# Gate columns computed inside the expert's products of a cross-attention and feed-forward kernel, in two parts over PSUM banks

## The chip, the cores and the metric

The kernel runs on one core of one Trainium2 chip. The metric is the device time of one execution in microseconds (us). Before the change the median of three runs is 202.86 us (202.62 to 203.35).

## The reference

Four batches, each with 512 tokens of 512 features. First a cross attention whose queries and keys come from ctx, then a feed-forward block with one shared path and one expert path scaled by a gate:

```python
# attention: query and key from ctx (512 x 256), 128 wide
attention = softmax(query @ key.T)                      # 512 x 512
x = x + einsum('bln,bmn->blm', layernorm(x), attention)
y = layernorm(x)
logits = einsum('bsd,ed->bse', y, W_gate)               # 8 experts
routing_weights, _ = top_k(logits, 2)
rw = softmax(routing_weights)
shared_out = relu(y @ W_up.T) @ W_down.T
x = x + shared_out + sum(rw) * (y @ W_expert)
```

## The kernel before

Every operand of TensorE is split into a high and a low part in fp16, and a product over four contraction tiles k is 12 matmuls: high by high, high by low, low by high (`product`, L277 to L282). PSUM has eight banks of 512 fp32 columns: `low(t)` is bank t, `high(t)` is bank 4 + t, t being a row tile of 128 tokens.

The engines run lists written out by hand, tied by semaphores. TensorE goes for each batch b through mix (attention by x, into low(t)), energies of the next batch (into the high banks), expert of tiles 0 to 2 (into low(t)), gates of all four tiles, up (four tiles f, into high(f)), expert of tile 3 and down (into high(t), once relu_low has read all of them) (L519 to L556). In the gates a tile takes eight matmuls of 16 or 8 columns into its own part of big[3], which is low(3) (L436 to L452); the expert of tile 3 uses the same bank and so waits for `logits_ready`. In batch 0 the gates are issued in two groups, behind expert tiles 1 and 2.

VectorE computes `residual(b, t)` (x2 from mix, with statistics; L805), `y_low` (L824), which together with ScalarE's `norm` (L629) and GpSimd's `power2` (L999) gives y_hl. SyncE turns it into yT by a transposing DMA, a tile each (`turn_y`, L232). Then come on VectorE the maxima of the next batch's energies, in batch 0 `weight_low` of wup (L829), attn_low, the gate (`gate_top`, `gate_route`, L835 to L856), and in turn `relu_low` (hT_lo, L867), `statistics1` of the next batch, `add_expert` (base, L858) and `finish` (L872). ScalarE does the high parts: norm, exps, wup_hi (L659), attn_high, wdown_hi, relu_high (L647), shift_x2, xT_high. GpSimd scales and splits the expert's weights (L1009 to L1017), the gate's (L1038) and wdown's, and makes xT_lo (L990).

`wexp` and `wgate` come in one load, all expert columns of a partition first and the gate's columns behind them (L76 to L80).

Of the kernel before, what the change touches and what calls it, by code (L numbers as in the profile page):

```python
# [5 lines left out]
ALU = mybir.AluOpType  # L6
# [5 lines left out]
P = 128  # L12
# [5 lines left out]
def build(nc, x, xT, ctxT, WqkbT, WupT, WdownT, Wexpg, out):  # L18
# [5 lines left out]
    E = Wexpg.shape[1] // KT - D  # L24
# [14 lines left out]
    with es:  # L39
# [35 lines left out]
        wgate_hl = sb("wgate_hl", [P, KT, 2, E], PART)  # L75
        wexpg = sb("wexpg", [P, KT * (D + E)])  # L76
        wexp = wexpg[:, 0:KT * D].rearrange("p (k d) -> p k d", k=KT)
        wgate = wexpg[:, KT * D:KT * (D + E)].rearrange("p (k e) -> p k e", k=KT)
        wexp_hi = sb("wexp_hi", [P, KT, D], PART)
        wexp_lo = sb("wexp_lo", [P, KT, D], PART)  # L80
# [27 lines left out]
        logits = sb("logits", [P, B, LT, E])  # L108
# [19 lines left out]
        wgate_scaled, wgate_hi_ready, wgate_split = sem("wgate_scaled"), sem("wgate_hi_ready"), sem("wgate_split")  # L128
# [62 lines left out]
        gate_bank = big[3]  # L191
# [16 lines left out]
        def _(sp):  # L208
# [43 lines left out]
            sp.dma_start(wexpg[:], Wexpg).then_inc(wexp_in, 16)  # L252
# [23 lines left out]
        def _(pe):  # L276
# [130 lines left out]
            def mix(b, tiles):  # L407
                pe.wait_ge(attnT_in, b * KT * 16)
                pe.wait_ge(xT_split, b * 2 + 2)
                for t in tiles:  # L410
                    pe.wait_ge(base_ready, (b - 1) * LT + t + 1)
                    mix_product(t, slice(0, D)).then_inc(mix_ready, 1)

            def expert(b, tiles):
                for t in tiles:
                    pe.wait_ge(yT_in[t], (b + 1) * 16)
                    pe.wait_ge(x2_ready, b * LT + t + 1)
                    if b == 0 and t < 2:

                        pe.wait_ge(qk_split, 5 + t)  # L420
                    if t == LT - 1:
                        pe.wait_ge(logits_ready, b + 1)
                    rows = slice(t * P, t * P + P)
                    if b == 0 and t == 0:

                        for k in range(KT):
                            pe.matmul(low(t)[:], yT[:, KT + k, rows], wexp_hi[:, k, :], start=(k == 0), stop=False)
                            pe.matmul(low(t)[:], yT[:, k, rows], wexp_hi[:, k, :], start=False, stop=False)
                            pe.wait_ge(wexp_split, k + 1)
                            mm = pe.matmul(low(t)[:], yT[:, k, rows], wexp_lo[:, k, :], start=False, stop=(k == KT - 1))  # L430
                        mm.then_inc(expert_ready, 1)
                        continue
                    product(low(t)[:], lambda k: yT[:, k, rows], lambda k: yT[:, KT + k, rows],
                            lambda k: wexp_hi[:, k, :], lambda k: wexp_lo[:, k, :], KT).then_inc(expert_ready, 1)

            def gates(b, tiles):  # L436
                if b == 0:
                    pe.wait_ge(wgate_split, 1)
                pe.wait_ge(x2_ready, b * LT + LT)

                if tiles[-1] == LT - 1:
                    pe.wait_ge(yT_in[LT - 1], (b + 1) * 16)
                for t in tiles:
                    rows = slice(t * P, t * P + P)
                    g = gate_bank[:, t * 2 * E:(t + 1) * 2 * E]
                    for k in range(KT):
                        pe.matmul(g, yT[:, k, rows], wgate_hl[:, k, :, :].rearrange("p a e -> p (a e)"),
                                  start=(k == 0), stop=False)
                        mm = pe.matmul(g[:, 0:E], yT[:, KT + k, rows], wgate_hl[:, k, 0, :],
                                       start=False, stop=(k == KT - 1))  # L450
                if tiles[-1] == LT - 1:
                    mm.then_inc(gate_ready, 1)  # L452

            def up(b):

                for f in range(KT):
# [5 lines left out]
                    if b == 0 and f == 0:  # L462

                        pe.wait_ge(wup_hi_ready, 1)
                        for k in range(KT):
                            pe.matmul(high(f)[:], wup_hi[:, k, rows], yT[:, k, :], start=(k == 0), stop=False)
                            pe.matmul(high(f)[:], wup_hi[:, k, rows], yT[:, KT + k, :], start=False, stop=False)
                        for k in range(KT):
                            pe.wait_ge(wup_split, k + 1)
                            mm = pe.matmul(high(f)[:], wup_lo[:, k, rows], yT[:, k, :], start=False, stop=(k == KT - 1))  # L470
                        mm.then_inc(up_ready, 1)
                        continue
# [3 lines left out]
            def down(b, tiles):  # L476
                if b == 0:
                    pe.wait_ge(wdown_split, KT)
                pe.wait_ge(hT_split, b * KT + KT)
                for t in tiles:  # L480
                    rows = slice(t * P, t * P + P)
                    for cols, to in down_parts(b, t):

                        if to is low(0):
                            pe.wait_ge(base_ready, b * LT + 1)
                        elif to is low(1):
                            pe.wait_ge(base_ready, b * LT + 2)
# [44 lines left out]
            expert(0, (0, 1))  # L532
            gates(0, (0, 1))
            expert(0, (2,))
            gates(0, (2, 3))
            up(0)
            expert(0, (3,))
            down(0, (0, 1, 2, 3))
            for b in (1, 2):
# [3 lines left out]
                gates(b, range(LT))  # L543
                up(b)
# [8 lines left out]
            gates(3, range(LT))  # L553
            up(3)
# [4 lines left out]
        def _(act):  # L559
# [133 lines left out]
            weight_scale(wexp_in, wgate, wgate_scaled)  # L693
            ctx_high(3)
            norm(0, 0)
            weight_round(wgate_scaled, 1, wgate_hl[:, :, 0, :], wgate, wgate_hi_ready)
# [6 lines left out]
            for b in range(B):  # L703
# [23 lines left out]
                relu_high(b, 2)  # L727
                if b + 1 < B:
                    xT_high(b + 1)
                relu_high(b, 3)  # L730

        @block.vector
        def _(dve):
# [101 lines left out]
            def gate_top(b):  # L835
                dve.wait_ge(gate_ready, b + 1)
                nc.vector.tensor_reduce(logits[:, b, :, :], gate_bank[:, 0:LT * 2 * E].rearrange("p (t a e) -> p t e a", t=LT, a=2),
                                        AX.X, ALU.add).then_inc(logits_ready, 1)
                dve.wait_ge(logits_ready, b + 1)
                for t in range(LT):  # L840
                    nc.vector.max(top[:, b, t, :], logits[:, b, t, :]).then_inc(top_ready, 1)
# [16 lines left out]
            def add_expert(b, t):  # L858
# [3 lines left out]
                if b >= 1:  # L862
                    dve.wait_ge(out_stored[t], b * 16)
                nc.vector.scalar_tensor_tensor(out=base[:, t, :], in0=low(t)[:], scalar=route[:, b, t:t + 1], in1=x2[:, t, :],  # L864
                                               op0=ALU.mult, op1=ALU.add).then_inc(base_ready, 1)
# [48 lines left out]
            qk_low(3)  # L914
            residual(0, 3)
            y_low(0, 2)
            for b in range(B):
# [27 lines left out]
                if b + 1 < B:  # L945
                    statistics1(b + 1, (0, 1))
                relu_low(b, 1)
                if b + 1 < B:
                    statistics1(b + 1, (2, 3))
                add_expert(b, 0)  # L950
                relu_low(b, 2)
                add_expert(b, 1)
# [134 lines left out]
```

## Time and profile before

| | us |
|---|---|
| median of three runs | 202.86 |
| the profiled execution | 203.18 |
| its span, first to last instruction | 201.4 |
| TensorE busy | 196.8 (98%) |
| VectorE busy | 129.7 (64%) |
| ScalarE busy | 88.8 (44%) |
| GpSimd busy | 63.4 (31%) |

The rows further down come from the same profiled execution. Matmuls are pipelined: the duration in a row of TensorE reaches over the start of the next ones, so the cost of one is read from the distance between starts. In rows of VectorE and ScalarE, too, an instruction can begin some tens of ns before the one ahead has ended.

### The profile page before, as it was taken

To read this page: it belongs to the slowest core of one execution; us is meant where nothing else is said; L and a number is where in the kernel's file an instruction comes from. 1 tells how busy PE (TensorE), PEld (TensorE's weight loads), DVE (VectorE), ACT (ScalarE), POOL (GpSimd) and SP (SyncE) were. 2 spreads that over 40 slices of the span, in tenths; PEclk is the share of its full clock that TensorE was granted. 3 is DMA by queue.
4 is the path that set the end of the run, shared out by engine and by line. 5 is a ranking of instruction groups with operands and counts; after the bars stand their busy time and mean duration, and the time that the engine had idled before them with its cause. 6 is when DMAs were issued, how large, how long until landed. Compare 5 with 4: busy or idle time off the path is not lost.

```text
span 201.4 us, 3057 instructions
## 1 busy us (share of the span) xinstructions
PE 196.8 (98%) x1135; PEld 96.6 (48%) x1135; DVE 129.7 (64%) x304; ACT 88.8 (44%) x149; POOL 63.4 (31%) x66
## 2 busy tenths in 40 slices
PE   7999999999989999999999999999999999999995
PEld 2449674444434444454444444454444444544444
DVE  2578999889962368868852459778845692136323
ACT  4589966869800043767600053757600541054000
POOL 1399987854960031200550032100640330000000
PEclk9999999999999999999999999999999999999999
DMA  6997885478535205588043205777011147000033
GB/s 226 327 419 262 229 369 106 86 228 108 103 111 202 104 3 104 103 254 164 5 168 145 104 0 107 129 245 149 2 44 63 24 82 184 27 0 0 0 107 104
DMA packets 36735, 26.17 MB, mean 130 GB/s; under 512 B 32240, under 2 KB 32624, under 8 KB 35440
## 3 DMA queue, kind: packets, MB, share of 16 engines
q1 hardware_dynamic: 36720, 25.98, 45.9%
q8 instruction: 9, 0.15, 0.3%
q14 instruction: 6, 0.05, 0.1%
HBM read 13.91 MB, written 4.19 MB: 90 GB/s over the span
## 4 chain that ended last, share of the span: by engine, by line
PE 76%; DVE 11%; ACT 5%; DMA 3%; POOL 1%; issue 1%; SPq 1%; ACTq 0%; DVEq 0%
PE big L279 23%; PE big L281 23%; PE big L280 23%; DMA ctx_sb<-in_ctxT 2%; PE big L335 2%; DVE wup_lo L832 1%; DMA wqkb<-in_WqkbT 1%; DVE hT_lo L869 1%; DVE y_hl L826 1%; DVE stats L793 1%; DVE base L864 1%; ACT attn L619 1%; DVE row_max L750 1%; ACT wdown_hi L663 1%; PE big L285 1%
## 5 line engine op out<-in xcount | busy, mean ns | idle before, releaser
L625 ACT ACTIVATE x<-x,neg_mean 128x512 f32<-128x512 f32 x16 | 11.6, 722 | 60.7 <-DVE neg_mean L821 60.7
L1002 POOL TENSOR_TENSOR rstd<-var,minus_half 128x1 f32<-128x1 f32 x16 | 13.1, 819 | 55.4 <-DVE neg_mean L821 55.4
L990 POOL TENSOR_TENSOR xT_lo<-xT_sb,xT_hi 128x1024 f16<-128x1024 f32 x8 | 16.9, 2130 | 32.8 <-ACT xT_hi L573 32.8
L876 DVE SCALAR_TENSOR_TENSOR base<-big,base 128x512 f32<-128x512 f32 (+2 forms) x18 | 11.4, 632 | 23.8 <-PE big L281 23.8
L279 PE MATMUL big<-wdown_hi,hT_hi 128*128 128x512 f16 (+2 forms) x72 | 25.2, 355 | 0.8 <-DVE hT_lo L869 0.8
L280 PE MATMUL big<-attnT,xT_hi 128*128 128x512 f16 (+2 forms) x84 | 26.0, 321 | 0.0
L281 PE MATMUL big<-attnT,xT_lo 128*128 128x512 f16 (+2 forms) x84 | 26.0, 321 | 0.0
L279 PE MATMUL big<-attnT,xT_hi 128*128 128x512 f16 (+2 forms) x84 | 25.9, 321 | 0.0
L280 PE MATMUL big<-wdown_lo,hT_hi 128*128 128x512 f16 (+2 forms) x72 | 25.2, 355 | 0.0
L281 PE MATMUL big<-wdown_hi,hT_lo 128*128 128x512 f16 (+2 forms) x72 | 25.2, 355 | 0.0
L279 PE MATMUL big<-wexp_hi,yT 128*128 128x512 f16 x60 | 22.8, 379 | 0.0
L280 PE MATMUL big<-wexp_lo,yT 128*128 128x512 f16 x60 | 22.7, 379 | 0.0
L281 PE MATMUL big<-wexp_hi,yT 128*128 128x512 f16 x60 | 22.7, 379 | 0.0
L281 PE MATMUL big<-yT,wup_lo 128*128 128x512 f16 x60 | 22.7, 379 | 0.0
L280 PE MATMUL big<-yT,wup_hi 128*128 128x512 f16 x60 | 22.7, 379 | 0.0
L279 PE MATMUL big<-yT,wup_hi 128*128 128x512 f16 x60 | 22.7, 379 | 0.0
L812 DVE SCALAR_TENSOR_TENSOR x<-big,rstd,x_sb 128x512 f32<-128x512 f32 x16 | 11.9, 746 | 7.4 <-PE big L281 7.4
L826 DVE SCALAR_TENSOR_TENSOR y_hl<-x,rstd,y_hl 128x512 f16<-128x512 f32 x16 | 12.0, 751 | 6.0 <-ACT y_hl L633 6.0
L869 DVE SCALAR_TENSOR_TENSOR hT_lo<-big,hT_hi 128x512 f16<-128x512 f32 x16 | 11.0, 687 | 7.3 <-ACT hT_hi L651 7.2
L633 ACT ACTIVATE y_hl<-x,rstd 128x512 f16<-128x512 f32 x16 | 11.6, 723 | 4.1 <-POOL rstd L1002 3.9
L651 ACT ACTIVATE hT_hi<-big 128x512 f16<-128x512 f32 x16 | 9.5, 593 | 8.3 <-PE big L281 8.1
L864 DVE SCALAR_TENSOR_TENSOR base<-big,route,x 128x512 f32<-128x512 f32 x16 | 11.5, 741 | 1.3 <-PE big L281 1.3
(139 smaller groups left out, 340.8 us busy)
## 6 DMA issues: line engine op xcount, KB each, us to landing
x_sb<-in_x SPq DMA_DIRECT2D x4, 1024.0 KB, 5.4
out<-base SPq DMA_DIRECT2D x15, 256.0 KB, 2.5
xT_sb<-in_xT SPq DMA_DIRECT2D x3, 1024.0 KB, 4.9
ctx_sb<-in_ctxT SPq DMA_DIRECT2D x4, 512.0 KB, 4.3
wexpg<-in_Wexpg SPq DMA_DIRECT2D x1, 1040.0 KB, 11.7
xT_sb<-in_xT SPq DMA_DIRECT2D x2, 512.0 KB, 7.3
wup<-in_WupT SPq DMA_DIRECT2D x1, 1024.0 KB, 12.0
wdown<-in_WdownT SPq DMA_DIRECT2D x1, 1024.0 KB, 9.3
```

The source lines that it names most:

```text
L279: pe.matmul(bank_out, lhs_hi(k), rhs_hi(k), start=(k == 0), stop=False)
L280: pe.matmul(bank_out, lhs_hi(k), rhs_lo(k), start=False, stop=False)
L281: mm = pe.matmul(bank_out, lhs_lo(k), rhs_hi(k), start=False, stop=(k == n - 1))
L625: nc.scalar.activation(x2[:, t, :], x2[:, t, :], ACT.Identity, bias=neg_mean2[:, b, t:t + 1]).then_inc(x2_centred, 1)
L633: nc.scalar.mul(y_hl[:, t, 0:D], x2[:, t, :], rstd2[:, b, t:t + 1]).then_inc(y_hi_ready, 1)
L812: nc.vector.scalar_tensor_tensor(out=x2[:, t, :], in0=low(t)[:], scalar=rstd1[:, b, t:t + 1], in1=x_sb[:, t, :], op0=ALU.mult, op1=ALU.add ...
L826: nc.vector.scalar_tensor_tensor(out=y_hl[:, t, D:2 * D], in0=x2[:, t, :], scalar=rstd2[:, b, t:t + 1], in1=y_hl[:, t, 0:D], op0=ALU.mult, ...
L864: nc.vector.scalar_tensor_tensor(out=base[:, t, :], in0=low(t)[:], scalar=route[:, b, t:t + 1], in1=x2[:, t, :], op0=ALU.mult, op1=ALU.add ...
L869: nc.vector.scalar_tensor_tensor(out=hT_lo[:, f, :], in0=high(f)[:], scalar=0.0, in1=hT_hi[:, f, :], op0=ALU.max, op1=ALU.subtract).then_i ...
L876: nc.vector.scalar_tensor_tensor(out=base[:, t, cols], in0=to[:, cols], scalar=1 / W_SCALE**2, in1=base[:, t, cols], op0=ALU.mult, op1=ALU ...
L990: nc.gpsimd.tensor_tensor(xT_lo[:, half, :], xT_sb[:, half, :], xT_hi[:, half, :], ALU.subtract).then_inc(xT_split, 1)
L1002: nc.gpsimd.tensor_tensor(rstd2[:, b, t:t + 1], var2[:, b, t:t + 1], minus_half[:, 0:1], ALU.pow).then_inc(rstd2_ready, 1)
```

## The change

The gate's eight columns now stand ahead of the expert's 512 in one tensor of 520 columns, and for tiles 0 to 2 the gate's logits come out of the expert's products. As a bank holds 512 columns, such a tile's 520 are computed in two parts: the first with the gate's 8 and 264, 272 or 280 expert columns into low(t), the rest of 248, 240 or 232 columns into a free part of low(3), low(0) or low(1). Tile 3 has its own gate product (`gate_last`), the gate's high and low parts side by side, and its expert product is as before but waits for the logits and for `add_expert(b, 0)`, which reads the rest of tile 0 from low(3). The waits of mix and of the last down parts follow the banks by `expert_read`.

In batch 0 the first up tile is computed in two column parts with the gate of tile 3 between them, y_low(0,2) goes ahead of residual(0,3), relu_high(0,3) ahead of xT_high(1), and VectorE takes relu_low and statistics in another order. Down's tile 0 waits for hT by contraction tile. In the later batches add_expert(b, 0) moves ahead of the statistics. Maxima for tiles 0 to 2 are read from PSUM. The gate's own scaling, rounding and subtraction are gone.

```diff
+        wexp = sb("wexp", [P, KT, E + D])
+        wexp_hl = sb("wexp_hl", [P, 2, KT, E + D], PART)
+        wexp_hi, wexp_lo = wexp_hl[:, 0, :, :], wexp_hl[:, 1, :, :]
...
-        gate_bank = big[3]
+        cuts = tuple(D // 2 + E * (t + 1) for t in range(LT - 1))
+        rests = (low(3)[:, 0:D - cuts[0]], low(0)[:, E + cuts[0]:], low(1)[:, E + cuts[1]:])
+        gate_pair = low(3)[:, D - cuts[0]:D - cuts[0] + 2 * E]
+        def expert_read(t):
+            return (2, 3, 3, 4)[t]
...
             def mix(b, tiles):
-                    pe.wait_ge(base_ready, (b - 1) * LT + t + 1)
+                    pe.wait_ge(base_ready, (b - 1) * LT + expert_read(t))
...
             def expert(b, tiles):
                     if t == LT - 1:
                         pe.wait_ge(logits_ready, b + 1)
+                        pe.wait_ge(base_ready, b * LT + 1)
+                        product(low(t)[:], lambda k: yT[:, k, rows], lambda k: yT[:, KT + k, rows],
+                                lambda k: wexp_hi[:, k, E:], lambda k: wexp_lo[:, k, E:], KT).then_inc(expert_ready, 1)
                         continue
+                    n = E + cuts[t]
+                    for k in range(KT):
+                        pe.matmul(low(t)[:, 0:n], yT[:, KT + k, rows], wexp_hi[:, k, 0:n], start=(k == 0), stop=False)
+                        pe.matmul(low(t)[:, 0:n], yT[:, k, rows], wexp_hi[:, k, 0:n], start=False, stop=False)
+                        pe.wait_ge(wexp_split, k + 1)
+                        pe.matmul(low(t)[:, 0:n], yT[:, k, rows], wexp_lo[:, k, 0:n], start=False, stop=(k == KT - 1))
+                    if t == 0:
+                        pe.wait_ge(x2_ready, b * LT + LT)
+                    product(rests[t], lambda k: yT[:, k, rows], lambda k: yT[:, KT + k, rows],
+                            lambda k: wexp_hi[:, k, n:], lambda k: wexp_lo[:, k, n:], KT).then_inc(expert_ready, 1)
+            def gate_last(b):
+                pe.wait_ge(yT_in[LT - 1], (b + 1) * 16)
+                pe.wait_ge(x2_ready, b * LT + LT)
+                rows = slice((LT - 1) * P, L)
+                for k in range(KT):
+                    pe.matmul(gate_pair.rearrange("p (a e) -> p a e", a=2), yT[:, k, rows], wexp_hl[:, :, k, 0:E],
+                              start=(k == 0), stop=False)
+                    mm = pe.matmul(gate_pair[:, 0:E], yT[:, KT + k, rows], wexp_hi[:, k, 0:E],
+                                   start=False, stop=(k == KT - 1))
+                mm.then_inc(gate_ready, 1)
+            def up_first():
+                pe.wait_ge(exp_ready, KT + 1)
+                pe.wait_ge(wup_hi_ready, 1)
+                for cols in (slice(0, (LT - 1) * P), slice((LT - 1) * P, L)):
+                    to = high(0)[:, cols]
+                    if cols.stop == L:
+                        gate_last(0)
+                    for k in range(KT):
+                        pe.matmul(to, wup_hi[:, k, 0:P], yT[:, k, cols], start=(k == 0), stop=False)
+                        pe.matmul(to, wup_hi[:, k, 0:P], yT[:, KT + k, cols], start=False, stop=False)
+                    for k in range(KT):
+                        pe.wait_ge(wup_split, k + 1)
+                        mm = pe.matmul(to, wup_lo[:, k, 0:P], yT[:, k, cols], start=False, stop=(k == KT - 1))
+                mm.then_inc(up_ready, 1)
...
             def down(b, tiles):
-                pe.wait_ge(hT_split, b * KT + KT)
+                    if t == 0:
+                        for k in range(KT):
+                            pe.wait_ge(hT_split, b * KT + k + 1)
+                            pe.matmul(high(0)[:], hT_hi[:, k, rows], wdown_hi[:, k, :], start=(k == 0), stop=False)
...
-            expert(0, (0, 1))
-            gates(0, (0, 1))
-            expert(0, (2,))
-            gates(0, (2, 3))
-            up(0)
+            expert(0, (0, 1, 2))
+            up_first()
+            up(0, (1, 2, 3))
...
-                gates(b, range(LT))
+                gate_last(b)
...
                 relu_high(b, 2)
+                if b == 0:
+                    relu_high(b, 3)
                 if b + 1 < B:
                     xT_high(b + 1)
...
             def gate_top(b):
                 dve.wait_ge(gate_ready, b + 1)
+                dve.wait_ge(expert_ready, b * LT + LT - 1)
+                nc.vector.tensor_reduce(logits[:, b, :], gate_pair.rearrange("p (a e) -> p e a", a=2),
                                         AX.X, ALU.add).then_inc(logits_ready, 1)
+                for t in range(LT - 1):
+                    nc.vector.max(top[:, b, t, :], low(t)[:, 0:E]).then_inc(top_ready, 1)
...
             def add_expert(b, t):
+                parts = ((slice(0, D), low(t)[:]),) if t == LT - 1 else (
+                    (slice(0, cuts[t]), low(t)[:, E:E + cuts[t]]), (slice(cuts[t], D), rests[t]))
...
+            y_low(0, 2)
             residual(0, 3)
-            y_low(0, 2)
...
                 relu_low(b, 0)
+                add_expert(b, 0)
+                if b == 0:
+                    for t in range(LT - 1):
+                        statistics1(1, (t,))
+                        relu_low(0, t + 1)
+                    statistics1(1, (LT - 1,))
+                    for t in range(1, LT - 1):
+                        add_expert(0, t)
```

## Rows read from the trace of the kernel before

**Rows 1.** The view of cores, and the page's busy times by engine.
```profile
core 0: 201.4 us, clock 1.000
...
PE 196.8 (98%) x1135; PEld 96.6 (48%) x1135; DVE 129.7 (64%) x304; ACT 88.8 (44%) x149; POOL 63.4 (31%) x66
```
**Rows 2.** Timeline of TensorE, batch 0: start us, duration us, engine, line, operation.
```profile
33.67 0.38 PE L427 MATMUL big<-wexp_hi,yT 128*128 128x512 f16 x1
...
39.35 0.39 PE L279 MATMUL big<-wexp_hi,yT 128*128 128x512 f16 x1
...
42.10 0.17 PE L447 MATMUL big<-wgate_hl,yT 128*128 128x16 f16 x1
...
45.09 0.38 PE L279 MATMUL big<-yT,wup_hi 128*128 128x512 f16 x1
...
56.44 0.38 PE L279 MATMUL big<-wdown_hi,hT_hi 128*128 128x512 f16 x1 [0.82 <-DVE hT_lo L869]
```
**Rows 3.** Timeline of TensorE, batch 1's first gate to batch 2's first gate.
```profile
87.51 0.17 PE L447 MATMUL big<-wgate_hl,yT 128*128 128x16 f16 x1
...
88.32 0.38 PE L279 MATMUL big<-yT,wup_hi 128*128 128x512 f16 x1
...
132.34 0.17 PE L447 MATMUL big<-wgate_hl,yT 128*128 128x16 f16 x1
```
**Rows 4.** Chain that ended last, batch 0: start us, us, what.
```profile
40.60 2.82 DVE wup_lo L832 x4
```
**Rows 5.** Timeline of TensorE: first and last of 19 and of 7.
```profile
26.20 0.27 PE L279 MATMUL big<-attnT,xT_hi 128*128 128x256 f16 x1
...
28.16 0.27 PE L279 MATMUL big<-attnT,xT_hi 128*128 128x256 f16 x1
...
197.42 0.22 PE L279 MATMUL big<-wdown_hi,hT_hi 128*128 128x128 f16 x1
...
197.75 0.22 PE L279 MATMUL big<-wdown_hi,hT_hi 128*128 128x128 f16 x1
```
**Rows 6.** Groups by line and shape: busy us, mean ns of one, idle before.
```profile
L279 PEld LDWEIGHTS big<-wexp_hi,yT 128*128 128x128 f16 x60 | 5.9, 98 | 7.0
```
**Rows 7.** Timeline of VectorE, batch 1.
```profile
78.55 0.74 DVE L812 SCALAR_TENSOR_TENSOR x<-big,rstd,x_sb 128x512 f32<-128x512 f32 x1
...
91.97 0.68 DVE L869 SCALAR_TENSOR_TENSOR hT_lo<-big,hT_hi 128x512 f16<-128x512 f32 x1
```
**Rows 8.** Timeline of VectorE, batch 0.
```profile
33.64 0.74 DVE L812 SCALAR_TENSOR_TENSOR x<-big,rstd,x_sb 128x512 f32<-128x512 f32 x1
...
35.49 0.74 DVE L826 SCALAR_TENSOR_TENSOR y_hl<-x,rstd,y_hl 128x512 f16<-128x512 f32 x1
...
37.49 0.75 DVE L826 SCALAR_TENSOR_TENSOR y_hl<-x,rstd,y_hl 128x512 f16<-128x512 f32 x1 [0.46 <-ACT y_hl L633]
...
48.67 0.69 DVE L852 SCALAR_TENSOR_TENSOR top_prob<-top_exp,top_inv 128x8 f32<-128x8 f32 x1
```
**Rows 9.** Groups by line and shape, VectorE.
```profile
L876 DVE SCALAR_TENSOR_TENSOR base<-big,base 128x256 f32<-128x256 f32 x1 | 0.4, 424 | 0.6 <-PE big L281 0.6
```
**Rows 10.** Timeline of ScalarE, batch 0.
```profile
32.90 0.72 ACT L633 ACTIVATE y_hl<-x,rstd 128x512 f16<-128x512 f32 x1
...
53.90 0.60 ACT L651 ACTIVATE hT_hi<-big 128x512 f16<-128x512 f32 x1
```
**Rows 11.** Timeline of GpSimd, batch 0.
```profile
32.77 1.15 POOL L1017 TENSOR_TENSOR wexp_lo<-wexpg,wexp_hi 128x512 f16<-128x512 f32 x1
...
48.18 4.52 POOL L1017 TENSOR_TENSOR wdown_lo<-wdown,wdown_hi 128x512 f16<-128x512 f32 x4 [5.03 <-ACT wdown_hi L663]
53.14 4.21 POOL L990 TENSOR_TENSOR xT_lo<-xT_sb,xT_hi 128x1024 f16<-128x1024 f32 x2 [0.44 <-ACT xT_hi L573]
```
**Rows 12.** DMA issues, 29 to 34 and 38 to 43 us: KB, us to landing.
```profile
yT<-y_hl SPq DMA_TRANSPOSE x2, 3.0
...
yT<-y_hl SPq DMA_TRANSPOSE x1, 3.7
```

More of the change, by code:

```diff
@@ L420, in expert @@
                         pe.wait_ge(qk_split, 5 + t)
+                    rows = slice(t * P, t * P + P)
                     if t == LT - 1:
                         pe.wait_ge(logits_ready, b + 1)
[L423 to L431, printed above, removed]
-                        continue
@@ L433, in expert @@
[L433 to L438, printed above, removed]
-                pe.wait_ge(x2_ready, b * LT + LT)
[L441 to L445, printed above, removed]
-                    for k in range(KT):
[L447 to L452, printed above, removed]
@@ L457, in up @@
+            def up(b, tiles):
+                for f in tiles:
                     if b < B - 1:
@@ L461, in up @@
                     rows = slice(f * P, f * P + P)
[L462 to L472, printed above, removed]
                     product(high(f)[:], lambda k: wup_hi[:, k, rows], lambda k: wup_lo[:, k, rows],
@@ L552, in _ @@
             expert(3, (0, 1, 2))
-            gates(3, range(LT))
-            up(3)
+            gate_last(3)
+            up(3, range(KT))
             expert(3, (3,))
@@ L863, in add_expert @@
                     dve.wait_ge(out_stored[t], b * 16)
-                nc.vector.scalar_tensor_tensor(out=base[:, t, :], in0=low(t)[:], scalar=route[:, b, t:t + 1], in1=x2[:, t, :],
-                                               op0=ALU.mult, op1=ALU.add).then_inc(base_ready, 1)
+                parts = ((slice(0, D), low(t)[:]),) if t == LT - 1 else (
+                    (slice(0, cuts[t]), low(t)[:, E:E + cuts[t]]), (slice(cuts[t], D), rests[t]))
+                for cols, at in parts:
+                    ins = nc.vector.scalar_tensor_tensor(out=base[:, t, cols], in0=at, scalar=route[:, b, t:t + 1],
+                                                         in1=x2[:, t, cols], op0=ALU.mult, op1=ALU.add)
+                ins.then_inc(base_ready, 1)
             def relu_low(b, f):
@@ L944, in _ @@
                 relu_low(b, 0)
[L945 to L949, printed above, removed]
[L950 to L954 removed]
+                add_expert(b, 0)
+                if b == 0:
[5 more added lines that the diff above has]
+                        add_expert(0, t)
+                else:
+                    if b + 1 < B:
+                        statistics1(b + 1, (0, 1))
+                    relu_low(b, 1)
+                    if b + 1 < B:
+                        statistics1(b + 1, (2, 3))
+                    relu_low(b, 2)
+                    add_expert(b, 1)
+                    add_expert(b, 2)
+                    relu_low(b, 3)
                 if b + 1 < B:
@@ L1036, in _ @@
             weight_low(wexp_hi_ready, 3, wexp_lo, wexp, wexp_hi, (3,), wexp_split)
-            pool.wait_ge(wgate_hi_ready, 1)
-            nc.gpsimd.tensor_tensor(wgate_hl[:, :, 1, :], wgate, wgate_hl[:, :, 0, :], ALU.subtract).then_inc(wgate_split, 1)
             power2(0, 3)
```

39 lines of the change are left out of this document (14 added, 25 removed).

## The prediction, made before the changed kernel was run

> **What bounds the kernel now.** The kernel runs on one core, so the view of cores only says that TensorE had its full clock, 2.4 GHz, through the whole span [rows 1]. The page gives TensorE 98% of the span as busy, VectorE 64%, ScalarE 44% and GpSimd 31% [rows 1]. A busy share of pipelined matmuls can hide gaps, so I counted them. In the matmul timeline, from 88.32 to 132.34 there lie 204 such products (up 48, expert 12, down 48, mix 48, energies 12, expert 36), so one starts every 44.02 us / 204 = 215.8 ns, with one semaphore wait or more ahead of most tiles [rows 3]. That is also the pitch inside one tile, so there are no gaps. The same count fits 56.44 to 87.51 (144 products) and the two stretches behind. So from 56.44 to the end nothing makes TensorE wait, and only a shorter list of matmuls makes the kernel shorter. Ahead of 56.44, in batch 0, it waits in three places: 0.10 us ahead of expert tile 2 (33.67 + 24 x 0.2158 + 16 x 0.0253 = 39.25, start at 39.35), 0.15 us ahead of gates 2 and 3 (39.35 + 12 x 0.2158 = 41.94, start at 42.10), and 0.99 us ahead of down (45.09 + 48 x 0.2158 = 45.09 + 10.36 = 55.45, start at 56.44), which the profile puts down to hT_lo on VectorE [rows 2]. The chain of waits agrees: behind batch 0 it is nearly all matmuls; within batch 0 it runs over VectorE, and wup_lo is its longest piece from 26 us on [rows 4].
>
> **What a matmul costs.** 18 products of 256 columns take 26.20 to 28.16, 108.9 ns each; six of 128 columns take 0.33 us, 55 ns each; the 32 gate products of 16 and 8 columns take 87.51 to 88.32, 25.3 ns each [rows 3, 5]. The first three lie on one line, columns / 2.4 GHz + 2.3 ns. The smallest sit on a floor of 25 ns.
>
> **Part 1, the gates of tiles 0 to 2 (all batches).** Before, a batch issues 32 gate products [rows 3]. 24 of them go: 24 x 25.3 ns = 0.61 us. The eight of the last tile stay (gate_last, 0.20 us). Their moving operand is now read in two pieces of eight columns from wexp_hl; no row shows that form. Its bounds are 25 ns (the floor of the contiguous form) and 55 ns (a 128-column product); I take 25, since 16 columns lie below the floor, and the far end would cost 16 x 30 ns = 0.5 us over the kernel.
>
> **Part 2, the expert's products in two parts.** Tile 0 becomes 12 products of 272 and 12 of 248 columns, tile 1 280 and 240, tile 2 288 and 232. By the line a pair covers 520 columns: 216.7 + 2 x 2.3 = 221.3 ns against 215.7, 5.6 ns more. Twelve pairs are 0.067 us a tile, three tiles 0.20 us a batch. No row shows these widths; 256 columns is within 32 of each of them, and the 128-column row shows that the 98 ns of a weight load [rows 6] don't set the pitch even at half that width. Where a load did set it, the price is in rival 3. The wait_ge on wexp_split now stands ahead of four products of every tile; before, such a wait on a long-reached value (exp_ready) stands between the last gate product and up, and 87.51 + 32 x 0.0253 = 88.32 leaves no time for it [rows 3], so I take them at nothing.
> Sum of a batch behind the first: -0.61 + 0.20 = -0.41 us, three batches -1.2 us. I take this as a gain in full, as TensorE is never late there. The new waits in these batches are met early. The rest of tile 0 goes to low(3) and waits for residual(b,3): in batch 1 that ends at 79.29, and the rest would start 1.39 us behind 79.74, at 81.1 [rows 7]. Expert tile 3 waits for add_expert(b,0), which now follows relu_low(b,0): in batch 1 that ends at 92.6, add_expert about 0.8 later, against 98 for expert tile 3 [rows 7]. Two halves of add_expert cost VectorE at most 2 x 0.42 us, by the form of 256 columns, instead of one step like the residual's 0.74 [rows 8, 9]; VectorE has idle stretches in each later batch, so this is hidden; without that cover it would be 0.1 us x 3 tiles a batch. The wait of mix and of the last down parts for one more add_expert is met some 10 us before by the same rows.
>
> **Part 3, batch 0, expert.** Tile 0 starts at 33.67 as before. Its first part takes 12 x 115.6 ns, to 35.06. Then it waits for residual(0,3). That stood at 33.64 to 34.38 and now stands behind y_low(0,2), which needs y_hi of ScalarE (end 33.62) and takes 0.66 us of VectorE's time: residual(0,3) ends at 35.04 to 35.1 [rows 8, 10]. Stall 0 to 0.1 us; I take 0. wexp_lo of k=3 ends at 33.92 and is needed at 34.9 [rows 11]. yT of tile 2 is written 1.85 us earlier (y_low at 33.64, not 35.49) and lands 3.0 us behind its issue, so at 37.4, ahead of tile 2 at 38.98 [rows 8, 12]. The three tiles end at 36.33, 38.98 and 41.64.
> In SP's queue the transpose of tile 2 moves up, and that of tile 3, with load_x(1) and the turn of attn behind it, moves back by the 0.66 us that y_low(0,3) is later; the gate's scale, round and subtract leave ScalarE and GpSimd. I take nothing for them: ScalarE's next steps there hang on the load of ctx and on var2, and GpSimd's on var2; if they did count, rival 2 is the case.
>
> **Part 4, batch 0, up.** up_first takes columns 0 to 383 first: 8 x 162.3 ns, to 42.93. Then it needs wup_lo. VectorE's y_low(0,3) hangs on residual(0,3) over variance, GpSimd's power and ScalarE, so it and all behind it slide by 0.66 us; wup_lo ended at 43.42 and ends at 44.08 [rows 4]. So TensorE stands for 0.6 us in all. Behind it lie one product of 384 columns (0.16), gate_last (0.20; yT of tile 3 lands at 38.93 + 3.7 = 42.6 at the latest, in time [rows 12]) and 12 of 128 columns (0.67): the first up tile ends at 45.1 to 45.15, against 45.09 before [rows 2]. The time won on gates in batch 0 goes into this wait. Three up tiles (36 x 215.8) end at 52.9, expert tile 3 at 55.5, where it was 55.45.
>
> **Part 5, batch 0, down.** Expert tile 3 now waits for add_expert(0,0). The gate of batch 0 ended at 48.67 + 0.69, with the sum of route about 49.5; slid by 0.66 it is 50.15, relu_low 0.6 and two halves 0.8: 51.55, 1.4 us ahead of 52.9 [rows 8]. Down tile 0 no longer waits for all of hT_lo but product by product. ScalarE's fourth relu stood behind xT_high and ran at 53.90 to 54.50; it now starts when up tile 3 is there, at about 53.1, and ends at 53.7 [rows 10]. VectorE then has relu_low(0,3) done near 55.25, after three more of its 0.6 us steps of statistics and two relu_low. Down needs the first share at 55.5 and the fourth 9 x 0.216 = 1.9 us later. wdown_lo ended at 52.70 and slides to 53.4 [rows 11]. The wait ahead of down goes: down starts at 55.5, against 56.44. With 0.05 for semaphores that is -0.9 us. What is late next is wup_lo, with its 0.6 us; behind down xT_lo of batch 1, which ended at 57.35, slides by ScalarE's relu and the wait for it, 1.6 us, to about 59; mix needs it at 55.5 + 48 x 0.2158 = 65.9, so it is hidden [rows 11].
>
> **Sum.** -1.2 (batches 1 to 3) - 0.9 (batch 0) = -2.1 us. The span of 201.4 becomes 199.3. The profiled execution took 203.18 us with 1.8 us around its span; it becomes 201.1. It lay 0.3 above the median of the runs, 202.86, so I forecast 200.8 on that scale.
>
> **Rivals.**
> 1. The wait for add_expert(0,0) takes the place of the one removed. The gate of batch 0 is the longest chain on VectorE, and the multiplication for top_prob alone took 0.69 us there for eight columns, beside GpSimd's subtract of 48.18 [rows 8, 11]. Max now reads PSUM, in a form that no row shows. If the route is 2.3 us later than before instead of 0.66, TensorE stands 0.9 us ahead of expert tile 3 and only the 1.2 us of the later batches stay: 201.7. Against it are 1.4 us of slack. Chance 0.15.
> 2. VectorE makes up the 0.66 us, as some steps ahead of wup_lo had waits in them (0.46 us ahead of y_low(0,3)) [rows 8]. Then up ends 0.7 us earlier: 200.1. Against it: that wait was for the very chain that slides. Chance 0.06.
> 3. Slower: weight loads set the pitch of the shorter products. If a product can't start before the load of 98 ns and the floor of 25 ns are over [rows 3, 6], every one takes 123 ns: 144 second parts at 102.3 on average cost 21 ns more, 144 first parts at 119 cost 4 ns more, 3.6 us together, less the 2.1: 204.4. It decides above 2.1 us / 288 = 7.3 ns a product. Against it stand the 55 ns of 128 columns, with the same loads. Chance 0.05.
> The Trainium skill ("TensorE: Matmul & The Clock Gate", Back-to-back issue gap) states for streams of load and matmul pairs about 81 ns at 128 columns and 131 ns at 512; an estimate on a straight line between them makes a split pair about 65 ns dearer than one product, over 9 us for 144 pairs, on the side of this rival. By that rule the trace disagrees: its streams of pairs run at 55 and 215.8 ns [rows 3, 5].
> 4. Nothing measurable: an unseen wait in each later batch eats the 0.4 us (a rest that waits for residual(b,3), 1.8 us of slack) and rival 1 the rest: 202.8. Chance 0.04.
>
> **How the numbers follow.** The forecast has 0.70. The bounds within it: 0.5 us for gate_last's form, 0.1 for the wait in tile 0, 0.3 for the runs: 200.3 to 201.4. To hold 8 in 10 and rivals 1 and 2 in part I give 200.1 to 201.9. 0.3% (0.6 us) is about what a measurement of this kernel can tell from no change. Forecast, rivals 1 and 2 are faster by more: 0.91; rival 4 gives 0.04 within; rival 3 0.05 slower.
>
> **What would show it.** In the profile after: 24 products of an expert tile at 99 to 122 ns a step (steps 1, 2; 123 for all is rival 3); 8 gate products a batch in 0.20 us; no gap ahead of down in batch 0, and start of down near 55.5; a gap of about 0.6 us in up_first, released by wup_lo; no gap ahead of expert tile 3 (one there, released by base, is rival 1); no idle TensorE in batches 1 to 3, with up of batch 1 starting about 1.3 us earlier than 88.32. The prediction is wrong if a gap appears behind batch 0 or if the products of two parts leave the line.

## The result, and the profile after

The changed kernel takes 200.81 us (median of six runs, 200.22 to 201.30), the kernel before 202.78 in the runs beside it: a ratio of 0.9898, 95% interval 0.9881 to 0.9914. The forecast was 200.8 in a range of 200.1 to 201.9. The profiled execution took 201.3 us with a span of 199.5.

The page of the changed kernel, by engine (for [rows 1]):

```profile
span 199.5 us, 3193 instructions
...
PE 195.4 (98%) x1195; PEld 109.1 (55%) x1195; DVE 131.3 (66%) x316; ACT 88.7 (44%) x147; POOL 62.6 (31%) x65
```

TensorE has 60 matmuls more and 1.4 us less busy time. The timeline of TensorE in batch 0 (start us, duration us, line, operation), to lay beside [rows 2]:

```profile
33.91 0.28 PE L438 MATMUL big<-wexp_hl,yT 128*128 128x272 f16 x1
...
35.18 0.28 PE L442 MATMUL big<-wexp_hl,yT 128*128 128x272 f16 x1
35.61 0.28 PE L286 MATMUL big<-wexp_hl,yT 128*128 128x248 f16 x1
...
43.51 1.11 PE L475 MATMUL big<-yT,wup_lo 128*128 128x384 f16 x4
44.46 0.17 PE L455 MATMUL big<-wexp_hl,yT 128*128 128x16 f16 x1
...
45.33 0.38 PE L286 MATMUL big<-yT,wup_hi 128*128 128x512 f16 x1
...
53.10 0.38 PE L286 MATMUL big<-wexp_hl,yT 128*128 128x512 f16 x1
...
55.69 0.38 PE L498 MATMUL big<-wdown_hi,hT_hi 128*128 128x512 f16 x1
```

Two waits are left. One is inside expert tile 0: a product of 272 columns takes 0.116 us, and the next starts 0.43 us behind it, so 0.31 us are a wait, for x2 of tile 3. The other is in the four wup_lo products: they take 0.95 us for 4 x 0.162, so 0.30 us are a wait. Between 45.33 and down nothing is idle: 48 products x 0.2158 are 10.36, and 45.33 + 10.36 is 55.69. The wait ahead of down is gone.

Batch 1 of the changed kernel, beside [rows 3]:

```profile
79.00 0.28 PE L438 MATMUL big<-wexp_hl,yT 128*128 128x272 f16 x1
...
80.39 0.27 PE L286 MATMUL big<-wexp_hl,yT 128*128 128x248 f16 x1
...
81.66 0.28 PE L438 MATMUL big<-wexp_hl,yT 128*128 128x280 f16 x1
...
86.98 0.17 PE L455 MATMUL big<-wexp_hl,yT 128*128 128x16 f16 x1
...
87.18 0.38 PE L286 MATMUL big<-yT,wup_hi 128*128 128x512 f16 x1
```

Twelve products of 272 columns take 1.39 us, twelve of 248 take 1.27, eight of gate_last 0.20. From the first expert product to up it is 8.18 us (79.00 to 87.18), and was 8.58: 36 x 0.2158 for the expert's products and 0.81 for the gates (87.51 to 88.32).

A whole time mixes this with the spread of the first loads: in the executions profiled here the first expert product of batch 0 started anywhere from 32.88 to 33.91 us. So all kernels below are compared by two stretches that are read between starts of matmuls: A, from the first expert product of batch 0 to the first product of down in batch 0, and B, from there to the first product of down in batch 3.

| kernel | ratio to before (95%) | A | B |
|---|---|---|---|
| before | 1 | 22.77 | 131.90 |
| changed | 0.9898 (0.9881 to 0.9914) | 21.78 | 130.73 |
| changed, again (c1) | 0.9893 (0.9876 to 0.9911) | 21.39 | 130.73 |
| e1 before, new order and down by piece | 0.9954 (0.9936 to 0.9971) | 21.69 | 131.91 |
| e9 before, down by piece alone | 0.9949 (0.9931 to 0.9968) | 21.54 | 131.90 |
| e2 changed, old order, down for all | 0.9987 (0.9972 to 1.0002) | 23.41 | 130.73 |
| e10 changed, old order, down by piece | 0.9873 (0.9851 to 0.9896) | 21.66 | 130.73 |
| e7 changed, new order, down for all | 0.9880 (0.9855 to 0.9904) | 21.79 | 130.73 |
| e5 before, gates twice | 1.0116 (1.0096 to 1.0136) | 22.52 | 134.30 |
| e4 changed, up in halves | 0.9919 (0.9899 to 0.9940) | 21.48 | 131.33 |
| e3 changed, residual first | 0.9881 (0.9863 to 0.9900) | 21.21 | 130.73 |
| e8 changed, wup early | 0.9875 (0.9856 to 0.9894) | 21.16 | 130.73 |
| e6 changed, both waits removed | 0.9880 (0.9860 to 0.9900) | 21.16 | 130.73 |
| e11 as e3, maxima ahead of y_low(0,2) | 0.9921 (0.9890 to 0.9951) | 22.26 | 130.73 |

B fell by 1.17 us, 0.39 a batch, and A by 0.99 (1.38 in c1). A and B come from one execution of each kernel. B repeats to 0.01 us; A of the changed kernel was 21.78 once and 21.39 once, so differences in A below some 0.4 us are not told from the spread between executions.

### The profile page after: what moved, and what is told of

Read it like the earlier page. It is cut to its first block, busy times and chain, and to the rows that moved or that the text cites. A ratio compares the mean times of both kernels' runs of the same rounds, so it can differ in the third digit from the quotient of the medians.

```text
span 199.5 us, 3193 instructions
## 1 busy us (share of the span) xinstructions
PE 195.4 (98%) x1195; PEld 109.1 (55%) x1195; DVE 131.3 (66%) x316; ACT 88.7 (44%) x147; POOL 62.6 (31%) x65
## 4 chain that ended last, share of the span: by engine, by line
PE 82%; DVE 8%; DMA 3%; ACT 3%; POOL 1%; issue 1%; SPq 1%; ACTq 0%
PE big L286 21%; PE big L288 21%; PE big L287 21%; PE big L442 2%; PE big L438 2%; PE big L439 2%; DMA ctx_sb<-in_ctxT 2%; PE big L342 2%; PE big L500 2%; PE big L498 2%; PE big L499 2%; DVE y_hl L847 2%; DVE wup_lo L853 1%; DMA wqkb<-in_WqkbT 1%; PE big L292 1%; DVE row_max L771 1%
## 5 line engine op out<-in xcount | busy, mean ns | idle before, releaser
L1038 POOL TENSOR_TENSOR rstd<-var,minus_half 128x1 f32<-128x1 f32 x16 | 12.6, 790 | 53.8 <-DVE neg_mean L842 53.8
L287 PE MATMUL big<-wdown_lo,hT_hi 128*128 128x512 f16 (+2 forms) x56 | 19.2, 349 | 0.0
L286 PE MATMUL big<-wdown_hi,hT_hi 128*128 128x512 f16 (+2 forms) x56 | 19.2, 349 | 0.0
L288 PE MATMUL big<-wdown_hi,hT_lo 128*128 128x512 f16 (+2 forms) x56 | 19.1, 349 | 0.0
L286 PE MATMUL big<-wexp_hl,yT 128*128 128x248 f16 (+3 forms) x64 | 18.8, 294 | 0.1
L287 PE MATMUL big<-wexp_hl,yT 128*128 128x248 f16 (+3 forms) x64 | 18.8, 294 | 0.0
L288 PE MATMUL big<-wexp_hl,yT 128*128 128x248 f16 (+3 forms) x64 | 18.8, 294 | 0.0
L890 DVE SCALAR_TENSOR_TENSOR base<-big,route,x 128x264 f32<-128x264 f32 (+6 forms) x28 | 13.0, 514 | 1.4 <-PE big L288 1.3
L442 PE MATMUL big<-wexp_hl,yT 128*128 128x272 f16 (+2 forms) x48 | 13.6, 283 | 0.0
L438 PE MATMUL big<-wexp_hl,yT 128*128 128x272 f16 (+2 forms) x48 | 13.6, 283 | 0.0
```

Of the source, the lines that this page charges most:

```text
L286: pe.matmul(bank_out, lhs_hi(k), rhs_hi(k), start=(k == 0), stop=False)
L287: pe.matmul(bank_out, lhs_hi(k), rhs_lo(k), start=False, stop=False)
L288: mm = pe.matmul(bank_out, lhs_lo(k), rhs_hi(k), start=False, stop=(k == n - 1))
L438: pe.matmul(low(t)[:, 0:n], yT[:, KT + k, rows], wexp_hi[:, k, 0:n], start=(k == 0), stop=False)
L442: pe.matmul(low(t)[:, 0:n], yT[:, k, rows], wexp_lo[:, k, 0:n], start=False, stop=(k == KT - 1))
L890: ins = nc.vector.scalar_tensor_tensor(out=base[:, t, cols], in0=at, scalar=route[:, b, t:t + 1], in1=x2[:, t, cols], op0=ALU.mult, op1=AL ...
```

## The experiments

**e1: the order of batch 0 alone.** The kernel before with the new lists of VectorE and ScalarE behind the gate of batch 0 and the product-wise wait of down; gates and expert as before.

```diff
 # TensorE, down
-                pe.wait_ge(hT_split, b * KT + KT)
+                    if t == 0:
+                        for k in range(KT):
+                            pe.wait_ge(hT_split, b * KT + k + 1)
...
 # ScalarE
                 relu_high(b, 2)
+                if b == 0:
+                    relu_high(b, 3)
 # VectorE
                 relu_low(b, 0)
+                if b == 0:
+                    add_expert(b, 0)
+                    for t in range(LT - 1):
+                        statistics1(1, (t,))
+                        relu_low(0, t + 1)
...
```

> The kernel before with only the new order of batch 0 behind the gate: the fourth relu_high ahead of xT_high(1), relu_low and statistics in turn, add_expert(0,0) directly behind relu_low(0,0), down's tile 0 waiting for hT tile by tile. Gates and expert products as before. My theory (the wait of 0.99 us ahead of down is one of order on VectorE and ScalarE, apart from the gates): down starts where up and expert end, 10.36 us behind the second up tile, the wait is gone, 1.0 us less: about 201.8 us. The rival theory (the gain comes from the gate columns in all four batches, the order only keeps it): the wait stays or comes back elsewhere, 202.5 or more.

Measured: 201.73 us against 202.48 of the kernel before beside it, and A is 1.08 us shorter. The timeline of TensorE:

```profile
51.98 0.38 PE L279 MATMUL big<-wexp_hi,yT 128*128 128x512 f16 x1
...
54.36 0.38 PE L281 MATMUL big<-wexp_hi,yT 128*128 128x512 f16 x1
54.57 0.38 PE L484 MATMUL big<-wdown_hi,hT_hi 128*128 128x512 f16 x1
```

Down follows the last expert product by 0.21 us, one pitch. This gain of batch 0 comes without the gate columns; B stays at 131.91.

**e9: one edit alone.** The kernel before with only the TensorE part of the diff above.

> The kernel before with one edit: down's tile 0 waits for hT tile by tile. hT_lo of the fourth tile ended at 56.3 there, and down, at 55.45, needs it nine products or 1.9 us later. My theory: this edit alone takes the whole 0.99 us: 201.8. The rival (order on VectorE and ScalarE is needed): a wait stays, 202.3 or more.

Measured: 201.77 us against 202.87, A 1.23 us shorter. This one edit takes the whole wait of 0.99 us; the other 0.24 are the two small waits for yT ahead of expert tile 2 and gates 2 and 3, which are absent in this execution. TensorE ahead of down:

```profile
54.84 0.38 PE L281 MATMUL big<-wexp_hi,yT 128*128 128x512 f16 x1
55.06 0.38 PE L484 MATMUL big<-wdown_hi,hT_hi 128*128 128x512 f16 x1
```

VectorE's timeline shows why (hT_lo of tiles 1 to 3):

```profile
50.87 0.67 DVE L876 SCALAR_TENSOR_TENSOR hT_lo<-big,hT_hi 128x512 f16<-128x512 f32 x1
...
53.31 0.68 DVE L876 SCALAR_TENSOR_TENSOR hT_lo<-big,hT_hi 128x512 f16<-128x512 f32 x1
...
55.22 0.68 DVE L876 SCALAR_TENSOR_TENSOR hT_lo<-big,hT_hi 128x512 f16<-128x512 f32 x1
```

The last ends at 55.90. Down started at 55.06 and needs it nine products later, at 57.0. The kernel before waited for data that its first nine products didn't read.

**e2: the gate columns with the old order.** The changed kernel with VectorE's and ScalarE's old lists (add_expert(b,0) still directly behind relu_low(b,0), as expert tile 3 needs it) and down waiting for all of hT.

```diff
+                pe.wait_ge(hT_split, b * KT + KT)
...
                 relu_low(b, 0)
                 add_expert(b, 0)
+                if b + 1 < B:
+                    statistics1(b + 1, (0, 1))
+                relu_low(b, 1)
+                if b + 1 < B:
+                    statistics1(b + 1, (2, 3))
+                relu_low(b, 2)
+                add_expert(b, 1)
+                add_expert(b, 2)
+                relu_low(b, 3)
```

> The changed kernel with the old order of batch 0 behind the gate: relu_high(0,3) behind xT_high(1), VectorE's list as in the later batches, down waiting for all of hT. My theory: in batch 0 relu_low(0,3) then comes behind two pairs of statistics and three add_experts, near 57.5 us, and down waits for it, against 55.7 in the changed kernel: 1.8 us more, about 202.6 us, of the gate only the 1.2 us of the later batches stay, less what is lost. The rival theory (the gate columns bring it in every batch): 201.3 or less.

Measured: 202.37 us against 202.48, a ratio of 0.9987 (0.9972 to 1.0002). The timeline of TensorE:

```profile
54.91 0.38 PE L288 MATMUL big<-wexp_hl,yT 128*128 128x512 f16 x1
57.06 0.38 PE L286 MATMUL big<-wdown_hi,hT_hi 128*128 128x512 f16 x1 [1.77 <-DVE hT_lo L884]
```

The wait ahead of down is 2.15 - 0.22 = 1.93 us, against 0.99 before the change. B keeps its 1.17 us, A gives 0.64 back, and the whole kernel can't be told from the one before: with neither half of the remedy, the gate columns come close to no change. (e2 keeps y_low(0,2) ahead of residual(0,3); the gate columns with that line undone too were not run with the old order.)

**e10 and e7: which half of the remedy.** e10 is e2 with down by piece; e7 is the changed kernel with down waiting for all of hT and the new order.

```diff
 # e7
+                pe.wait_ge(hT_split, b * KT + KT)
                 for t in tiles:
-                    if t == 0:
...
```

> The changed kernel with the old order of VectorE and ScalarE behind the gate in batch 0, but the wait by product in down. hT_lo of the fourth tile came at about 57.0 in the kernel with the old order; down's tile 0, at 55.1 us, needs it at 57.1. My theory: a wait of 0 to 0.3 us inside down's tile 0, 200.6 to 201.0. The rival (the order is what counts): 202.4 as with the old order and the wait for all.

> The changed kernel with down's tile 0 waiting for all of hT again, the new order kept. My theory: relu_low(0,3) ends near 55.0 us, before expert tile 3 does (55.1 to 55.7), so the wait by product adds nothing here: 200.7, no gap ahead of down. The rival (the wait by product is what removed the 0.99 us): a gap of some 0.9 us, 201.6.

Measured: 200.16 and 200.41 us against 202.87. A is 21.66 and 21.79, with no gap ahead of down in either (54.93 to 55.15 and 54.57 to 54.79). The rows of TensorE, e10 and then e7:

```profile
54.93 0.38 PE L288 MATMUL big<-wexp_hl,yT 128*128 128x512 f16 x1
55.15 0.38 PE L497 MATMUL big<-wdown_hi,hT_hi 128*128 128x512 f16 x1
```
```profile
54.57 0.38 PE L288 MATMUL big<-wexp_hl,yT 128*128 128x512 f16 x1
54.79 0.38 PE L286 MATMUL big<-wdown_hi,hT_hi 128*128 128x512 f16 x1
```

So in the changed kernel the two halves of the remedy, the order and the wait by piece, each remove the wait, and together they do no more. In e10 it is close: the last hT_lo ends at 56.93 us, and down needs it nine products behind 55.15, at 57.1.

**e5: does a gate product cost in batch 0?** The kernel before with every gate product issued twice.

```diff
-                    for k in range(KT):
+                    for k in 2 * tuple(range(KT)):
                         pe.matmul(g, yT[:, k, rows], ...
```

> The kernel before with every gate product issued twice (the same values again, 128 products more). My theory: 0.81 us more in each of batches 1 to 3, and nothing in batch 0, where the 0.7 us more ahead of up are taken from the 0.99 us wait ahead of down: 2.4 us more, 205.2 on the scale of 202.8. The rival (gate products cost in all four batches alike): 3.2 us more, 206.0.

Measured: 205.07 us against 202.75, 2.3 us more. B grows by 2.40, 0.80 a batch; A does not grow (22.52 against 22.77). TensorE ahead of down in batch 0:

```profile
55.37 0.38 PE L281 MATMUL big<-wexp_hi,yT 128*128 128x512 f16 x1
55.79 0.38 PE L279 MATMUL big<-wdown_hi,hT_hi 128*128 128x512 f16 x1
```

The wait there is 0.20 us and was 0.99, and the small waits for yT (0.24) are gone: the 0.80 us of the 32 more products were paid out of these three waits. So gate products added in batch 0 of the kernel before cost nothing, and those of the other batches cost their full 25 ns each (2.40 us for 96).

**e4: the price of a product's second part.** Every up tile but the first in two halves of 256 columns.

```diff
-                    product(high(f)[:], ..., lambda k: yT[:, k, :], ...).then_inc(up_ready, 1)
+                    for cols in (slice(0, L // 2), slice(L // 2, L)):
+                        mm = product(high(f)[:, cols], ..., lambda k: yT[:, k, cols], ..., KT)
+                    mm.then_inc(up_ready, 1)
```

> The changed kernel with every up tile but the first also computed in two column halves: 15 tiles x 12 = 180 products more, the columns the same. My theory (columns / 2.4 GHz + 2.3 ns): 0.4 us more, about 201.2 us. The rival that weight loads set the pitch (98 + 25 ns a product, so 246 against 216 for a pair): 5.4 us more, about 206. The Trainium skill's rates of 81 and 131 ns (TensorE: Matmul & The Clock Gate, Back-to-back issue gap), some 65 ns more a pair by estimate: 11.7 us more, about 212.5.

Measured: ratio 0.9919 against 0.9893 of the changed kernel, 0.5 us more by the medians' ratios. Batch 1's up:

```profile
86.79 0.27 PE L286 MATMUL big<-yT,wup_hi 128*128 128x256 f16 x1
...
97.27 0.38 PE L286 MATMUL big<-wexp_hl,yT 128*128 128x512 f16 x1
```

It takes 10.48 us where it took 10.36 (97.54 less 87.18): 48 products more for 0.12 us, 2.5 ns each. B grows by 0.60, of which 144 x 2.5 ns = 0.36 is this; the other 0.24 is one wait ahead of expert tile 2 in batch 2, where yT was just late in this execution (of three transposes one landed 4.1 us behind its issue and the others 3.1, and in the changed kernel all three 3.0 to 3.1). The rival of weight loads asked for 5.4 us and falls. The Trainium skill ("TensorE: Matmul & The Clock Gate", Back-to-back issue gap) states sustained rates of about 81 ns at 128 columns and 131 ns at 512 for streams of load and matmul pairs; this trace disagrees, with 109 ns at 256 columns (10.48 us / 96) and 215.8 ns at 512.

**c1, e3, e8, e6: the two waits that the change left.** c1 is the changed kernel unaltered. e3 puts residual(0,3) ahead of y_low(0,2) again. e8 moves wup_hi into ScalarE's idle time and a quarter of wup_lo into VectorE's. e6 is e8 and also writes x2 of tile 3 ahead of y_low(0,2), with its statistics behind it (residual calls the function it is given between the two).

```diff
 # e3, VectorE
-            y_low(0, 2)
             residual(0, 3)
+            y_low(0, 2)
 # e8, ScalarE
             norm(0, 2)
+            weight_high(wup_in, wup_hi[:], wup[:], wup_hi_ready)
             norm(0, 3)
 # e8, VectorE
                     maxima(b + 1, 0)
+                    if b == 0:
+                        weight_low(wup_hi_ready, wup_lo, wup, wup_hi, wup_split, (0,))
                     y_low(b, 3)
...
 # e6, VectorE, besides
-            y_low(0, 2)
-            residual(0, 3)
+            residual(0, 3, lambda: y_low(0, 2))
```

> The changed kernel once more, unaltered, beside the next three on the same chip. Both theories: 200.8 us, 0.99 of the kernel before.

> The changed kernel with residual(0,3) ahead of y_low(0,2) again, as before the change. My theory (residual(0,3) being 0.7 us later is what makes tile 0 wait 0.31 us and wup_lo late): the wait in tile 0 goes, wup_lo ends 0.7 us earlier; instead tile 2 waits some 0.3 us for its yT. The first up tile ends 0.3 us earlier, about 200.5 us. The rival theory (the early yT of tile 2 is worth more than that): 0.3 us or more slower, 201.1 or more.

> The changed kernel with wup_hi on ScalarE ahead of norm(0,3), where ScalarE waits 2.8 us for var2, and the first quarter of wup_lo on VectorE ahead of y_low(0,3), where it waits 0.76 us. My theory: the 0.30 us wait of TensorE for wup_lo goes and the gate chain of batch 0 is 0.7 us earlier: 0.3 us less than the changed kernel, 200.5. The rival (the time comes back as a wait ahead of expert tile 3 or down): 200.8.

> As e8_wup_early, and x2 of tile 3 is written ahead of y_low(0,2), with its statistics behind it. My theory: the wait of 0.31 us in tile 0 goes too, and yT of tile 2 is still in time: 0.6 us less than the changed kernel, 200.2. The rival (the time comes back as a wait further on): 200.5 to 200.8.

Measured: 200.59 (c1), 200.36 (e8) and 200.40 (e6) against 202.75, and 200.28 (e3) against 202.48. In c1 the wait in tile 0 is absent and the one for wup_lo 0.23 us (43.00 to 43.88 for 4 x 0.162):

```profile
43.00 1.04 PE L475 MATMUL big<-yT,wup_lo 128*128 128x384 f16 x4
43.88 0.17 PE L455 MATMUL big<-wexp_hl,yT 128*128 128x16 f16 x1
```

In e3, e8 and e6 TensorE has no gap at all between 26 us and the end of its work; A is 21.21, 21.16 and 21.16, which is 0.2 us less than in c1 and 0.6 less than in the first profile of the changed kernel. e3 is the plainest: it undoes one line of the change. Rows of TensorE in e3:

```profile
34.87 0.28 PE L442 MATMUL big<-wexp_hl,yT 128*128 128x272 f16 x1
34.99 0.27 PE L286 MATMUL big<-wexp_hl,yT 128*128 128x248 f16 x1
...
38.95 0.30 PE L438 MATMUL big<-wexp_hl,yT 128*128 128x288 f16 x1
...
43.58 0.17 PE L455 MATMUL big<-wexp_hl,yT 128*128 128x16 f16 x1
...
54.81 0.38 PE L498 MATMUL big<-wdown_hi,hT_hi 128*128 128x512 f16 x1
```

The wait for tile 2's yT that I expected of e3 did not come either. Of e6 I expected 0.3 us less than of e8 (200.2); it came out alike (200.40). As e8, like c1, had no wait in tile 0 in its execution, e6 doesn't show whether its own edit removes that wait. The intervals of the whole times overlap, so the runs' times don't show that any of the three beats the changed kernel; the only sign of it is stretch A, read from one execution of each.

**e11: GpSimd's power beside two kinds of VectorE work.** e3 with the first maxima of batch 1 ahead of y_low(0,2).

```diff
                     maxima(b + 1, 0)
+                    if b == 0:
+                        y_low(0, 2)
                     y_low(b, 3)
```

> The kernel with residual(0,3) first, and the first maxima of batch 1 ahead of y_low(0,2) on VectorE, so that GpSimd's power for tile 3 runs beside a reduction of one PSUM operand and not beside y_low, which reads two SBUF operands. My theory (the power instruction waits for y_low's use of SBUF): its row falls from 1.04 to 0.54 us at about 35.2 us. The rival (its length hangs on the tile or on chance): it stays at 1.04. Tile 2's yT comes 0.7 us later, so TensorE waits ahead of tile 2 by some 0.7 us: about 200.9 us in all.

Measured: 200.84 us against 202.98. The power of tile 3 on GpSimd's timeline, in e3 and then in e11:

```profile
35.19 1.04 POOL L1038 TENSOR_TENSOR rstd<-var,minus_half 128x1 f32<-128x1 f32 x1 [1.66 <-DVE neg_mean L842]
```
```profile
34.66 0.55 POOL L1039 TENSOR_TENSOR rstd<-var,minus_half 128x1 f32<-128x1 f32 x1 [1.66 <-DVE neg_mean L842]
```

The same instruction took half the time when VectorE reduced a PSUM bank beside it (row_max at 34.55) and not y_low (at 35.09 in e3). The later yT of tile 2 costs TensorE 1.09 us at 39.39, more than the 0.7 expected:

```profile
39.39 0.30 PE L438 MATMUL big<-wexp_hl,yT 128*128 128x288 f16 x1 [0.92 <-DMA yT<-y_hl]
```

## Why the prediction was right, and where it was not

The measured median lies 0.01 us from the forecast. That is luck: the single runs of the changed kernel spread over 1.1 us, and of the forecast's steps in batch 0 two missed.

**Parts 1 and 2, the batches behind the first: right.** -1.2 us was forecast, B fell by 1.17 (131.90 to 130.73). The pitches stand on the line: 272 columns 1.39 / 12 = 116 ns, 248 columns 1.27 / 12 = 106 ns. gate_last in its strided form took 0.20 us, the lower of the bounds. e4 measured the term that the line rests on, 2.5 ns a product for 2.3. The new waits were met early: B is 130.73 in every kernel with the gate columns but e4, whatever was done to batch 0.

**Part 3, the wait in tile 0: missed in size.** I took 0 in bounds of 0 to 0.1 us. The profile of the changed kernel shows 0.31, e7 0.33, e10 0.19, and c1, e2 and e4 none. The reason is in VectorE's rows:

```profile
34.06 0.83 DVE L847 SCALAR_TENSOR_TENSOR y_hl<-x,rstd,y_hl 128x512 f16<-128x512 f32 x1
34.81 0.74 DVE L833 SCALAR_TENSOR_TENSOR x<-big,rstd,x_sb 128x512 f32<-128x512 f32 x1
...
38.29 0.75 DVE L847 SCALAR_TENSOR_TENSOR y_hl<-x,rstd,y_hl 128x512 f16<-128x512 f32 x1 [0.76 <-ACT y_hl L652]
...
41.33 2.90 DVE L853 SCALAR_TENSOR_TENSOR wup_lo<-wup,wup_hi 128x512 f16<-128x512 f32 x4
```

y_low(0,2) started 0.42 us later than the residual it displaced [rows 8], while TensorE started 0.24 later, and it took 0.83 us, not 0.74: the residual ended at 35.55, and the first part of tile 0 at 33.91 + 1.39 = 35.30. A place with a margin of nothing should have had the spread of the two engines as its bound.

**Part 4, wup_lo: right in place, too large.** I forecast a slide of 0.66 us and a wait of 0.6. Against the start of the expert, wup_lo ends at 44.23 - 33.91 = 10.32 us, and was at 43.42 - 33.67 = 9.75: a slide of 0.57. In c1 it ends at 43.64 - 33.72 = 9.92, a slide of 0.17. The waits are 0.30 and 0.23. Two things made them shorter than 0.6. In the first profile TensorE itself came 0.31 us later, by the wait in tile 0. And part of rival 2 was true: with y_low(0,2) moved away, the power of tile 3 ran beside row_max and took 0.55 us for 1.04 in the kernel before, which e3 and e11 reproduce. From neg_mean of tile 3 on VectorE to ScalarE's y_hl it was 1.30 us (35.43 to 36.73) and is 0.94 (36.60 to 37.54), so 0.36 of the 0.66 were made up there, by GpSimd's shorter row. The wait that rival 2 named, 0.46 us ahead of y_low(0,3), did not shrink: it is 0.76.

The two misses cancel in the first profile, and that is luck. The forecast was one wait of 0.6 us; there were two, 0.31 + 0.30. They stand against 0.36 us of saved products and the two waits for yT (0.25) that are gone, so the first up tile ends 11.42 us behind the first expert product in the changed kernel (45.33 - 33.91) and 11.42 in the one before (45.09 - 33.67). In c1 the waits are 0.23 in all, and it ends 11.03 behind (44.75 - 33.72). That gate time saved in batch 0 goes at least in part into waits on VectorE was the forecast, and e5 shows the same from the other side.

**Part 5, down: right in size, loose in cause.** -0.9 us was forecast with 55.5 for its start; A fell by 0.99 and down started at 55.69. I listed both the order and the wait by piece without saying which carries it. e7, e9 and e10 show that either does. e2 shows what the forecast left unsaid: without either, the gate columns make the wait ahead of down 0.94 us longer. The last hT_lo on VectorE, in the kernel before and then in e2:

```profile
55.61 0.68 DVE L869 SCALAR_TENSOR_TENSOR hT_lo<-big,hT_hi 128x512 f16<-128x512 f32 x1
```
```profile
56.23 0.69 DVE L884 SCALAR_TENSOR_TENSOR hT_lo<-big,hT_hi 128x512 f16<-128x512 f32 x1
```

It starts 0.62 us later: the gate chain ahead of it has slid by 0.25, and the three add_experts that stand ahead of it in both lists take 0.4 more now that each is two instructions. TensorE, for its part, reaches down 0.32 us earlier (54.91 + 0.22 = 55.13, and was 55.45).

**Rivals.** Rival 1 (expert tile 3 waits for add_expert(0,0)) did not come: expert tile 3 starts at 53.10, one pitch behind up, and add_expert(0,0) ended at 51.74. Rival 3 fell by e4 and by every expert tile. Rival 4 fell by stretch B. Rival 2 was true in part, as said under part 4.

## What to carry to other kernels

Count the matmuls between two rows and divide: where the count fits, only a shorter list of matmuls helps. Here each product of 128 columns or more costs its columns at 2.4 GHz plus 2.3 to 2.5 ns and the smallest 25 ns, so folding small products into large ones paid (0.39 us a batch) even though each large one was cut in two. In a stage where TensorE waits for another engine, the same saving is worth nothing until the wait is gone; there, first ask whether the waiting instruction needs all that it waits for (one edit, e9, was worth 1.0 us here, and together with e7 and e10 it shows that finer waits and a better order can replace each other). A line that moves one engine's step ahead of another's should be tried both ways: undoing it (e3) cost nothing that the runs show.

## What the runs showed of the hardware that I had not expected

GpSimd's power on one column (L1002 before, L1038 after) takes 0.54 to 0.55 us or 0.99 to 1.04 us and little else. It is long beside y_low, which reads x2 and y_hl from SBUF. It is short with nothing of VectorE beside it (0.54 at 71.55 us in the kernel before), beside a reduction of a PSUM bank, beside bn_stats, which reads one SBUF operand, and beside the residual, which reads one PSUM and one SBUF operand. e11 changed that neighbour alone and the row went from 1.04 to 0.55. The Trainium skill ("SBUF — State Buffer", SBUF: two separate sides) states that VectorE with two SBUF inputs and a GpSimd instruction that reads SBUF hold a shared port pair in turn, for a whole instruction each. These rows agree: where the neighbour has two SBUF inputs the row is 0.5 us longer, though that the 0.5 us are waiting is not shown by a row of its own. The power of four columns (L995 before, L1031 after) took 1.01 to 1.05 us, also beside add_expert, which reads one PSUM and one SBUF operand as the residual does. Its length needs another reason, and no run looked for it.

A matmul whose moving operand comes in two pieces of eight columns keeps the 25 ns pitch of the contiguous form (eight gate products, four of them of this form, in 0.20 us). Semaphore waits on values long reached, a dozen more a batch among the expert's products, cost nothing that the rows show: with four of them, twelve products of 272 columns take 1.39 us, and the line without them gives 12 x 115.6 ns = 1.39.
